# Sums of the path codes on TensorE and ScalarE, finer pieces of the weights, and another hand-over between two recurrences

### Which function is being tuned?

```python
# per sequence: align the normalised x (512 rows) with ctx (512 rows), width 512
D = pairwise_euclidean(ctx, layernorm(x))
R[i, j] = D[i, j] + min(R[i-1, j], R[i, j-1], R[i-1, j-1])       # 512 x 512, row by row
# backtrack from the last corner: diagonal, up or left, whichever predecessor is smallest
x = x + (for each j: sum of the ctx rows i on the path in column j)
# feed-forward, with blockwise FP4 quantisation (blocks of 16) of activations and weights
h = silu(linear(q(layernorm(x)), q(w_gate))) * linear(q(..), q(w_up))
x = x + linear(q(h), q(w_down))                                   # 512 -> 1408 -> 512
```

### What was edited?

The sum of the two comparisons of a chunk, one VectorE instruction before, is made by two accumulating matmuls on TensorE and a copy by ScalarE for the first 78 chunks; the last two stay on VectorE, and the last chunk's rows hold comparisons and no weights. VectorE's comparisons take four places of a chunk instead of five. `over` is held twice, and `above` and the code matrices are BF16. Units 25 to 28 of the weights go in pieces of 64. The path starts when the codes are ready and waits for the last turns at its first count; the first edges of the path are written by GpSimd ahead of time instead of exchanged.

```diff
         if step < 2:
-            if chunk == CHUNKS_ - 1:
-                dve.wait_ge(codes_done, chunk)
-            nc.vector.tensor_tensor(over[:, some, ::-1], left, u[:, u0:u0 + rows, 1:1 + CW], ALU.is_ge)
+            if chunk > 1:
+                dve.wait_ge(codes_summed, min(chunk - 1, SUMMED))
+            nc.vector.tensor_tensor(over[:, h, some, ::-1], left, u[:, u0:u0 + rows, 1:1 + CW], ALU.is_ge)
...
-            if q in CODE_ROWS and chunk:
+            if chunk == CHUNKS_ - 1:
+                if q < 2:
+                    compare(dve, chunk - 1, 2 * q + 1)
+                if q == 2:
+                    compare(dve, chunk - 1, 4)
+            elif q in CODE_ROWS and chunk:
                 compare(dve, chunk - 1, CODE_ROWS.index(q))
...
+        def sum_codes(chunk):
+            pe.wait_ge(codes_copied, chunk)
+            nc.tensor.matmul(sums[:, :, :], c["blocked"][:, :], above[:, chunk % 2, :, 2:CW + 2],
+                             start=True, stop=False)
+            nc.tensor.matmul(sums[:, :, :], c["ident"][0:PD, 0:PD], over[:, chunk % 2, :, :],
+                             start=False, stop=True).then_inc(codes_summed, 1)
...
                 if pair >= 2 and chunk:
                     turn(chunk - 1, pair - 2)
+                if pair == 0 and 0 <= chunk - 2 < SUMMED:
+                    sum_codes(chunk - 2)
                 fill.tensor(pe, chunk, pair)
...
                 if pair == 0 and chunk > 1:
                     keep_turns(chunk - 2)
-                if pair == 3 and chunk:
-                    for group in late_groups(chunk - 1):
+                if pair == 1 and 0 <= chunk - 2 < SUMMED:
+                    act.wait_ge(codes_summed, chunk - 1)
+                    nc.scalar.activation(codes.cells((chunk - 2) * CH, CH), sums[:, :, :],
+                                         ACT.Copy).then_inc(codes_copied, 1)
+                if pair == 3 and 1 < chunk:
+                    for group in late_groups(chunk - 2):
                         after(group)
-        for group in late_groups(CHUNKS_ - 1):
-            after(group)
+        for chunk in (CHUNKS_ - 2, CHUNKS_ - 1):
+            for group in late_groups(chunk):
+                after(group)
         keep_turns(CHUNKS_ - 2)
         keep_turns(CHUNKS_ - 1)
-        act.wait_ge(turns_kept, CHUNKS_)
-        act.sem_inc(codes_ready, 1)
...
+        self.nc.gpsimd.tensor_copy(codes.edges(ROWS - LAG, LAG),
+                                   c["last_edge"][0:PD, :].to_broadcast([PD, LAG])).then_inc(self.cleared, 1)
...
             if step == 0:
+                if chunk == 0:
+                    dve.wait_ge(turns_kept, CHUNKS_)
...
-        dve.wait_ge(codes_ready, CB)
+        dve.sem_inc(row_done, skipped)
+        dve.sem_inc(placed, 1 + skipped // 2)
+        dve.wait_ge(codes_ready, CB - 1)
...
-                if done + LAG < SLOTS:
+                if skipped < done < SLOTS - LAG:
...
-CODE_ROWS = (1, 2, 3, 4, 5)
+CODE_ROWS = (1, 2, 3, 4)
+SUMMED = CHUNKS_ - 2
...
+    if chunk == CHUNKS_ - 1:
+        return []
...
-FINE = 25
+FINE = 29
```

More of the change, by code:

```diff
@@ L60, in constant_tiles @@
         columns=sb("columns", [P, S]),
-        minus_ident=sb("minus_ident", [P, P], F16), code_plus=sb("code_plus", [PD, PD], F16),
-        code_minus=sb("code_minus", [PD, PD], F16), one=sb("one", [P, 1], F32),
+        minus_ident=sb("minus_ident", [P, P], F16), code_plus=sb("code_plus", [PD, PD], BF16),
+        code_minus=sb("code_minus", [PD, PD], BF16), blocked=sb("blocked", [PD, PD], BF16), one=sb("one", [P, 1], F32),
         past_end=sb("past_end", [P, NT, B], F32),
@@ L83, in make_constants @@
                     ("minus_magic", -MAGIC), ("magic", MAGIC), ("minus_ident", 0.0), ("code_plus", 0.0),
-                    ("code_minus", 0.0), ("one", 1.0)):
+                    ("code_minus", 0.0), ("blocked", 0.0), ("one", 1.0)):
         fill(c[name][:, :], v)
@@ L107, in make_constants @@
                                      base=-(b * CB + partition), pattern=[[0, 1]], channel_multiplier=1))
-    for name, value in (("minus_ident", -1.0), ("code_plus", KCODE), ("code_minus", -KCODE)):
+    for name, value in (("minus_ident", -1.0), ("code_plus", KCODE), ("code_minus", -KCODE), ("blocked", BLOCKED)):
         t = c[name]
@@ L163, in distances @@
         STEPS = 5
-        IDENT = 18
+        IDENT = 19
         FIRST = TILES.index((B - 1, 0)) + 1
@@ L475, in __init__ @@
         self.u = sb("u", [PD, 2 * CH, 1 + CW])
-        self.above = sb("above", [PD, 2, CH, CW + 4], F16)
+        self.above = sb("above", [PD, 2, CH, CW + 4], BF16)
         self.filled = es.enter_context(nc.semaphore("rings_filled"))
@@ L529, in late_groups, with recurrence @@
     return [g for g in range(CB - 1) if (S + LAG * g + LAG - 1) // CH == chunk]
-def recurrence(nc, es, block, table, rings, edge, al, codes, gr, late, codes_ready, path_room, c, fill, stored):
+def recurrence(nc, es, block, table, rings, edge, al, codes, gr, late, codes_ready, turns_kept, path_room, c, fill, stored):
     def sem(name):
@@ L538, in recurrence @@
     Dr, R, u, above = rings.Dr, rings.R, rings.u, rings.above
-    over = es.enter_context(nc.sbuf_tensor("f_over", [PD, CH, CW], F16))
+    over = es.enter_context(nc.sbuf_tensor("f_over", [PD, 2, CH, CW], F16))
+    sums = es.enter_context(nc.psum_tensor("f_sums", [PD, CH, CW], F32))
     turns = al[0:PD, 0:CH * (1 + CW)].rearrange("p (s j) -> p s j", j=1 + CW)
-    (min_done, row_done, shifted, placed, above_done, codes_done, turns_summed, turns_kept) = (
-        sem(n) for n in ("min_done", "row_done", "shifted", "placed", "above_done", "codes_done",
-                         "turns_summed", "turns_kept"))
+    (min_done, row_done, shifted, placed, above_done, codes_done, turns_summed) = (
+        sem(n) for n in ("min_done", "row_done", "shifted", "placed", "above_done", "codes_done", "turns_summed"))
+    codes_summed, codes_copied = sem("codes_summed"), sem("codes_copied")
     d_loaded = rings.loaded
@@ L580, in compare @@
             rows = rows_of(chunk)
-            if chunk >= CHUNKS_ - 2:
-                dve.wait_ge(above_done, above_by(chunk + 1))
+            dve.wait_ge(above_done, above_by(chunk + 1))
             nc.vector.scalar_tensor_tensor(codes.cells(chunk * CH, rows), above[:, chunk % 2, 0:rows, 2:CW + 2],
-                                           BLOCKED, over[:, 0:rows, :], ALU.mult, ALU.add).then_inc(codes_done, 1)
+                                           BLOCKED, over[:, chunk % 2, 0:rows, :], ALU.mult, ALU.add).then_inc(codes_done, 1)
     @block.vector
@@ L597, in _ @@
             fill.vector(dve, chunk, 2 * q)
+            if chunk == CHUNKS_ - 1 and q < 2:
+                compare(dve, chunk - 1, 2 * q)
             dve.wait_ge(min_done, s + 1)
@@ L606, in _ @@
                 fill.vector(dve, chunk, 2 * q + 1)
-        for step in range(5):
-            if CODE_ROWS[step] >= rows_of(CHUNKS_ - 1):
-                compare(dve, CHUNKS_ - 2, step)
         dve.wait_ge(row_done, ROWS)
@@ L615, in _ @@
     def _(pool):
-        path_room.clear(pool, gr)
+        path_room.clear(pool, gr, codes, c)
     @block.tensor
@@ L651, in after @@
         def after(group):
-            act.wait_ge(codes_done, (S + LAG * group + LAG - 1) // CH + 1)
+            at = (S + LAG * group + LAG - 1) // CH
+            if at < SUMMED:
+                act.wait_ge(codes_copied, at + 1)
+            else:
+                act.wait_ge(codes_done, at + 1 - SUMMED)
             cells = codes.cells(S + LAG * group, LAG)
@@ L808, in __init__, with clear @@
         self.cleared = es.enter_context(nc.semaphore("path_room_cleared"))
-    def clear(self, pool, gr):
+    def clear(self, pool, gr, codes, c):
         for t, v in ((self.N[:, :, :], 0.0), (self.red[:, :], 0.0),
@@ L813, in clear, with path @@
             self.nc.gpsimd.memset(t, v).then_inc(self.cleared, 1)
-CLEARED = 4
+        self.nc.gpsimd.tensor_copy(codes.edges(ROWS - LAG, LAG),
+                                   c["last_edge"][0:PD, :].to_broadcast([PD, LAG])).then_inc(self.cleared, 1)
+CLEARED = 5
 EARLY_CHUNK, SHARE_CHUNK = 70, 77
-def path(nc, es, block, edge, al, codes, gr, codes_ready, room, c, out_counts, fill, early, x, ctx_in):
+def path(nc, es, block, edge, al, codes, gr, codes_ready, turns_kept, room, c, out_counts, fill, early, x, ctx_in):
     def sem(name):
@@ L924, in _ @@
     def _(act):
-        act.wait_ge(room.cleared, CLEARED)
-        act.sem_inc(row_done, skipped)
-        act.sem_inc(placed, 1)
         def place(done):
-            act.wait_ge(shifted, done // 2 + 1)
+            act.wait_ge(shifted, (done - skipped) // 2 + 1)
             nc.scalar.activation(codes.edges(SLOTS - 1 - done - LAG, 2), edge[:, (done // 2) % 2, 0:2], ACT.Identity,
@@ L937, in _ @@
             for pair in range(CH // 2):
-                if chunk * CH + 2 * pair + 1 + LAG < SLOTS:
+                if skipped < chunk * CH + 2 * pair + 1 < SLOTS - LAG:
```

(6 more changed lines are left out.)

### Where does the old version spend its time?

How to read it: one execution, slowest core, us unless ns; L and a number is a source line. 1 busy time by engine, 2 the same in 40 slices (tenths; PEclk the granted TensorE clock), 3 DMA queues, 4 the chain that set the end, 5 groups by cost and what they waited for, 6 DMA issues and landing times. The chain is left out here.

```text
span 795.4 us, 12679 instructions; the slowest of 8 cores (792.6 to 795.4 us)
## 1 busy us (share of the span) xinstructions
PE 545.0 (69%) x2896; PEld 303.0 (38%) x2896; DVE 713.1 (90%) x4157; ACT 346.7 (44%) x1100; POOL 90.8 (11%) x109
## 2 busy tenths in 40 slices
PE   3964666666666666754445556556687979999996
PEld 2423344444344443432223333233243434445452
DVE  5788999999999999989999999999759968887792
ACT  3663444444544456655555455554022222233231
POOL 3330000000000000000000000000055342312220
PEclk9885555555555555555555555555599989999999
DMA  8122112111111111220000010000200000000000
GB/s 250 54 74 47 23 25 36 25 36 24 23 38 23 34 26 24 40 89 14 14 11 27 12 28 23 25 1 1 66 27 1 15 26 27 14 1 14 14 14 26
DMA packets 55464, 25.70 MB, mean 32 GB/s; under 512 B 44644, under 2 KB 45156, under 8 KB 55392
## 3 DMA queue, kind: packets, MB, share of 16 engines
q1 hardware_dynamic: 55392, 24.90, 12.8%
HBM read 19.66 MB, written 5.23 MB: 31 GB/s over the span
## 5 line engine op out<-in xcount | busy, mean ns | idle before, releaser
L639 PE MATMUL edge<-f_R,shift_back 64*64 64x2 f32 x636 | 117.8, 253 | 109.3 <-DVE f_R L599 103.6
L639 PEld LDWEIGHTS edge<-f_R,shift_back 64*64 64x64 f32 x636 | 90.4, 201 | 172.3 <-DVE f_R L599 172.3
L671 ACT ACTIVATE f_u<-edge,big_edge 64x2 f32<-64x2 f32 x318 | 82.3, 259 | 147.3 <-PE edge L639 145.2
L870 DVE TENSOR_TENSOR_SCAN b_N<-codes,b_N 64x33 f16<-64x33 f16 x636 | 134.9, 212 | 3.2 <-ACT codes L933 0.3
L901 PE MATMUL edge<-b_N,shift_on 64*64 64x2 f16 x318 | 66.7, 210 | 96.2 <-DVE b_N L870 91.3
L933 ACT ACTIVATE codes<-edge,last_edge 64x2 f16<-64x2 f32 x318 | 83.7, 263 | 99.2 <-PE edge L901 94.5
L1709 PE MATMUL m_gu<-wgu,m_xT 128*128 128x512 f16 (+1 forms) x576 | 122.4, 370 | 6.0 <-DVE m_h L1589 5.5
L599 DVE TENSOR_TENSOR_SCAN f_R<-f_u,f_Dr 64x17 f32<-64x17 f32 x636 | 110.2, 173 | 1.8
L593 DVE TENSOR_TENSOR f_u<-f_R 64x16 f32<-64x16 f32 x636 | 101.3, 159 | 1.2 <-PEq L167 0.9
L901 PEld LDWEIGHTS edge<-b_N,shift_on 64*64 64x64 f16 x318 | 39.4, 124 | 139.8 <-DVE b_N L870 138.8
L1709 PEld LDWEIGHTS m_gu<-wgu,m_xT 128*128 128x128 f16 x576 | 56.6, 100 | 64.8 <-DVE m_h L1589 7.0
(11 more groups left out here) (180 smaller groups left out, 954.4 us busy)
## 6 DMA issues: line engine op xcount, KB each, us to landing
p_raw<-in_L_ffn_w_gate_dram SPq DMA_DIRECT2D x11, 256.0 KB, 2.9
p_raw<-in_L_ffn_w_up_dram SPq DMA_DIRECT2D x11, 256.0 KB, 2.8
f_Dr<-table SPq DMA_DIRECT2D x160, 16.0 KB, 1.9
d_xin<-in_x_dram SPq DMA_DIRECT2D x4, 512.0 KB, 8.1
table<-d_s SPq DMA_DIRECT2D x8, 256.0 KB, 2.0
m_craw<-in_ctx_dram SPq DMA_DIRECT2D x2, 1024.0 KB, 7.6
m_xin<-in_x_dram SPq DMA_DIRECT2D x8, 256.0 KB, 2.7
p_raw<-in_L_ffn_w_down_dram SPq DMA_DIRECT2D x8, 256.0 KB, 2.6
```

The source lines that it names most:

```text
L639: nc.tensor.matmul(edge[:, (s // 2) % 2, 0:2], c["shift_back"][:, :], R[:, r - 1:r + 1, CW], start=True, stop=True).then_inc(shifted, 1)
L671: nc.scalar.activation(u[:, at:at + 2, 0], edge[:, (s // 2) % 2, 0:2], ACT.Identity, bias=c["big_edge"][0:PD, 0:1]).then_inc(placed, 1)
L870: nc.vector.tensor_tensor_scan(N[:, rho, 0:1 + 2 * CW], codes.halves(SLOTS - 1 - done), N[:, (rho + 1) % BODY, 0:1 + 2 * CW], 1.0, ALU.is_ ...
```

### How fast was the old version?

| | |
|---|---|
| time, median of 3 runs | 796.99 us (796.89 to 797.27) |
| time of the profiled execution | 797.18 us |
| its span, slowest core | 795.4 us |
| VectorE busy | 713.1 us, 90% |
| TensorE busy | 545.0 us, 69% |
| ScalarE busy | 346.7 us, 44% |
| VectorE, 250 to 300 us (recurrence) | busy 50.00 us, 449 instructions |
| TensorE, ScalarE, 250 to 300 us | busy 33.47 us, 24.50 us; granted clock 0.50 |
| edge matmul of the recurrence (L639) | 636, mean 253 ns |
| edge placing by ScalarE (L671) | 318, mean 259 ns |
| turn of a block of weights on TensorE (L1278) | 132, mean 475 ns |

### What happened to the run time?

The edit saved 0.88% of the run time.

The changed kernel takes 790.82 us (median of 4 runs) against 796.95 us before; the ratio is 0.9912, 95% interval 0.9891 to 0.9934. (One of the four runs, 805.33 us, had two cores of one die at a lower clock; the ratio leaves it out, and without it the median is 790.65 us.) So it is faster, by 6 to 8 us: 6.1 us here and 7.7 us when measured again.

| us | before | after |
|---|---|---|
| start of the recurrence | 58.5 | 59.0 |
| recurrence, first to last scan | 285.2 | 280.0 |
| last scan to the path's first scan | 4.3 | 3.4 |
| path, first to last scan | 207.7 | 206.1 |
| the path's last scan to the last sum of the output | 234.5 | 234.9 |

What follows compares the result with a forecast made beforehand. The prediction took VectorE to bound the kernel where the change acts, by distances between instruction starts. Gains of 4.7, 3.5 and 1.2 us (9.4 us), less 0.9 us for late exchanges, gave 788.5 us, range 784.5 to 793.

Steps and rivals of the forecast that it cites:

- 4.7 us expected from the sum: Recurrence: VectorE swaps the 0.18 us sum for a 0.12 us piece, saving 0.06 us in each of 78 chunks.
- Late edge exchanges: Recurrence: two matmuls and one ScalarE copy per chunk ahead of the edge exchanges scans wait for; 0.9 us allowed as loss.
- The slower outcome at 807 us: Recurrence: sums ahead of the next edge hold scans up 0.25 us per chunk, 19.5 us in all; slower given 0.05.
- 3.5 us expected from narrower pieces: Path: 87 places go from 128-wide to 64-wide, which is 116 rows at 30 ns saved each.
- Its price of a wide row: Path: 338 ns per row with wide pieces against 308 ns with narrow ones, 30 ns a row.
- the weights still end at nearly the same row: Path: the 70 or so places won in the recurrence take up the added pieces, leaving the weights' end nearly unmoved.
- 1.2 us expected: Between the recurrences, 4.29 us scan to scan: turn copies and first edge exchange leave, some 2 us of ScalarE work stays.
- its net term: Recurrence: the 4.7 us gain from the sum less the 0.9 us allowed for late exchanges.

### Why was the prediction right, and which of its steps were not?

The forecast was 788.5 us, 784.5 to 793, faster. The time was 790.82 us, and 789.62 us when measured again. **The main cause of the gain is that the weighted sum of the two comparisons left VectorE.** With only the new hand-over between the recurrences, the new number types and the second buffer left of the change, the kernel took 796.84 us; with the sum also moved to TensorE and ScalarE, and its place on VectorE left empty, 791.45 us. That is 5.4 of the 7.7 us by which the change came out below the kernel before (797.29 us) on the same chip. Filling the place with weights brought 1.8 us more (789.61 us), the finer pieces 0.0 us (789.62 us), and the hand-over by itself 0.45 us, which its interval (ratio 0.9985 to 1.0003) does not tell from nothing.

*The recurrence: 4.7 us expected from the sum, 5.2 us measured (285.2 to 280.0 us).* The size held: from scan to minimum a row took 0.274 us with the sum between and takes 0.22 us with a 64-wide piece, and the rows that held the sum, one per chunk, went from 39.3 to 34.5 us in total, 4.8 of the 5.2 us. The reason given did not hold. The prediction read VectorE's unbroken busy time as throughput, so that each instruction costs the 0.12 us or more until the next one starts. By that, an empty place would have shortened the recurrence by 78 times 0.12 us, 9 us; it shortened it by 0.5 us (280.0 to 279.5 us). The distance from one start to the next is here not always what an instruction takes of the engine; it also holds waits. The rows are bound by dependency: the minimum starts 0.21 us after the scan whose result it reads, even with nothing between. A 64-wide instruction hides in that wait; the 128-element sum stood about 0.055 us out of it. The forecast came out near because it compared the sum with a piece, and not with an empty place.

The Trainium skill, in "VectorE: DVE Perf Modes", section "Rules for kernel authors", says of chained operations: "Minimize op *count*, not sems". In this loop the count weighed little: one VectorE instruction less per chunk was worth 0.5 us over 78 chunks, and one narrower instruction per chunk 5.2 us.

*Late edge exchanges: 0.9 us set against the gain, none seen.* The two matmuls take 0.29 and 0.31 us and had ended 0.25 us before the next edge in the stretch from 252 to 253 us. In the rows whose scan waits for an edge, the mean distance from the minimum to that scan was 0.2235 us before and is 0.221 us after (medians of eight cores). The slower outcome at 807 us, with the sums delaying the scans in every chunk, therefore did not come.

*The path: 3.5 us expected from narrower pieces, 1.6 us measured (207.7 to 206.1 us).* This step failed. Its price of a wide row was nearly right: rows 300 to 510 of the path, where narrow pieces took the place of wide ones, became 3.2 us shorter (69.6 to 66.4 us). What it put at nothing are the rows behind, which became longer: the last 66 rows took 25.7 us instead of 24.6 us. And the finer pieces did not bring the 1.6 us. With units 25 to 28 in pieces of 128 and all else as in the change, 288 rows are done in 96 us in the middle of the path, with pieces of 64, 305, worth 5.4 us. But the narrow pieces are about twice as many, and the weights end 33 us later (200.7 against 167.4 us after the path's start, row 620 against row 516), in rows that also carry the alignment's early steps (VectorE work for the sums over the path). There the same 17 rows are lost again: the path takes 206.1 us with the finer pieces and 206.0 us without. The prediction held that "the weights still end at nearly the same row", which was so against the kernel before (row 614), but it is the places won in the recurrence that paid for it. Filling them took the path from 209.2 to 206.0 us. Of these 3.2 us, 1.5 us made up for the path of the kernel with only the new hand-over (209.2 us against 207.7 us before); 1.7 us are left.

*Between the recurrences: 1.2 us expected, 0.9 us measured (4.3 to 3.4 us).* The chain is ScalarE's queue, as forecast. The hand-over alone takes off 1.6 us (4.3 to 2.7 us); in the changed kernel a copy of sums and two copies of weights stand ahead of the late groups, and 3.4 us pass. The forecast counted the copy of sums and not the copies of weights. It also left out that the last chunk's rows gave up their weights for this: with the hand-over alone the path was 1.5 us longer, nearly as much as the hand-over won. That the displaced weights lengthened it is likely and not shown.

The terms were 4.7, 3.5, 1.2 and minus 0.9, 8.5 us together; the three stages measured 5.2, 1.6 and 0.9 us, 7.7 us. The path fell 1.9 us short and the stretch between 0.3 us; the recurrence came out 1.4 us better than its net term and covered most of that. That the total lies within 1 us is in part luck.

### What carries over to other kernels?

Where two dependent instructions of one engine alternate with independent ones, an unbroken busy row need not mean throughput: measure the distance of the dependent pair with a wide, a narrow and no instruction between, and move only what is longer than the wait. Work that hides in such waits is nearly free, so ask not how much of it there is but in which rows it ends up; cutting it finer helps where the rows are too long for their filler, and costs where the extra instructions spill into rows that are already full.

### What did the runs show of the hardware that was not expected?

On VectorE a minimum that reads the scan just ahead of it started 0.21 us after that scan's start with nothing between, 0.22 us with a 64-wide instruction and 0.274 us (mean) with a 64x128 sum: a place on an engine can be full and cost almost nothing.

The recurrence started between 56.8 and 60.9 us on the eight cores of one execution, and between 57.4 and 58.9 us in the next profiled execution of the same kernel. The stages after it agree to about half a microsecond. In both executions the core that started last was the slowest, and the difference between these two starts (60.9 and 58.9 us) is most of that between the times, 790.65 and 788.49 us. Why the starts differ is open.
